# List arithmetic of groups 16 to 103 on GpSimd and ScalarE, another warm-up of TensorE, and two chunks projected ahead of group 0

### What is the reference?

```python
edge_index = jnp.stack([src, dst])
rel_vec = rel_emb[clip(edge_type, 0, 63)]
msg = (x[src] + rel_vec) @ W_msg.T + b_msg
agg = segment_sum(msg, dst) / max(degree, 1)
x = layernorm(x + x @ W_self.T + b_self + agg)

def sage_conv(x, W_l, W_r, b):
    return segment_mean(x[src], dst) @ W_l.T + b + x @ W_r.T
h = swish(sage_conv(x, W1_l, W1_r, b1))
x = layernorm(x + sage_conv(h, W2_l, W2_r, b2))
```

### What was edited?

The arithmetic of the lists of groups 16 to 103 moves: VectorE keeps the block numbers, the comparison for the next node, the next block and the second row; GpSimd makes the rest as 32-bit integers in four more lists, from the clipping of the bases to the placed offsets; ScalarE casts three of the results to fp16 (`halve`, behind groups 9, 12 and 14). In the prologue the order of the list operations for groups 0 to 15 is another, the first of them waits for the first-destination list alone, VectorE zeroes part of the one-hot slots first, and TensorE runs nine unread products of those zeros in place of five of the counting row. Chunks 0 and 1 are projected ahead of group 0, every later chunk one group earlier, and the transfer of the node features is cut into four pieces in place of three.

```diff
-PROJECTED = (-1, 0, 1, 2, 3, 4, 5)
+PROJECTED = (-1, -1, 0, 1, 2, 3, 4)
-CUTS = (0, 1, 3, 7)
+CUTS = (0, 1, 2, 4, 7)
+HALVED = (9, 12, 14)
-UNREAD = 5
+UNREAD = 9
...
+            pool.wait_ge(constants, 16)
+            pool.wait_ge(dst_in[1], 32)
+            pool.wait_ge(base_ready, 1)
+            nc.gpsimd.tensor_scalar(base_i[:, some], by_tile(first_i)[:, some, 0], 0, LAST_BASE,
+                                    ALU.max, ALU.min).then_inc(base_ready, 1)
+            pool.wait_ge(base_ready, 2)
+            nc.gpsimd.tensor_tensor(of(start_i), of(first_i), bases, ALU.subtract
+                                    ).then_inc(whole_step, 1)
+            nc.gpsimd.tensor_tensor(of(from_i), of(dst_i), bases, ALU.subtract
+                                    ).then_inc(whole_step, 1)
+            pool.wait_ge(whole_step, 1)
+            pool.wait_ge(place_ready, 1)
+            nc.gpsimd.tensor_scalar(place_i[:, span], of(start_i), 0, MOST_SHIFT,
+                                    ALU.max, ALU.min).then_inc(place_ready, 1)
+            pool.wait_ge(block_found, 1)
+            nc.gpsimd.tensor_scalar(of(aft_i), of(block_i), HALVES[1].start, None, ALU.is_ge
+                                    ).then_inc(whole_step, 1)
+            nc.gpsimd.tensor_scalar(of(row_i), of(block_i), P, None, ALU.mult
+                                    ).then_inc(whole_step, 1)
+            pool.wait_ge(whole_step, 4)
+            nc.gpsimd.tensor_tensor(of(row_i), of(src_i), of(row_i), ALU.subtract
+                                    ).then_inc(whole_step, 1)
+            pool.wait_ge(place_ready, 2)
+            nc.gpsimd.tensor_tensor(of(offset_i), of(from_i), place_i[:, span], ALU.subtract
+                                    ).then_inc(whole_step, 1)
+            pool.wait_ge(whole_step, 6)
+            nc.gpsimd.tensor_scalar(of(placed_i), of(offset_i), FORE, None, ALU.mult
+                                    ).then_inc(whole_step, 1)
+            nc.gpsimd.tensor_scalar(of(lead_i), of(offset_i), -FORE * (TILE_W - 1), None, ALU.add
+                                    ).then_inc(whole_step, 1)
+            pool.wait_ge(whole_step, 7)
+            nc.gpsimd.tensor_tensor(of(placed_i), of(placed_i), of(block_i), ALU.add
+                                    ).then_inc(whole_step, 1)
+            pool.wait_ge(whole_step, 8)
+            nc.gpsimd.tensor_tensor(of(lead_i), of(lead_i), of(aft_i), ALU.mult
+                                    ).then_inc(whole_step, 1)
+            pool.wait_ge(whole_step, 10)
+            nc.gpsimd.tensor_tensor(of(placed_i), of(placed_i), of(lead_i), ALU.subtract
+                                    ).then_inc(whole_step, 1)
...
+            def halve(step):
+                span = slice(FIRST, GROUPS)
+                pairs = slice(FIRST * PAIRS, GROUPS * PAIRS)
+                act.wait_ge(whole_step, (2, 5, 11)[step])
+                if step == 1:
+                    nc.scalar.copy(edge_row[:, pairs, 1, :],
+                                   row_i.rearrange("p (h t) -> p h t", t=PAIR)[:, pairs]
+                                   ).then_inc(halved, 1)
+                else:
+                    to, made = ((edge[:, FROM_BASE, :], from_i), (edge[:, PLACED, :], placed_i)
+                                )[step // 2]
+                    nc.scalar.copy(by_tile(to)[:, span], by_tile(made)[:, span]
+                                   ).then_inc(halved, 1)
...
             high_bits(0)
+            high_bits(1)
...
+                if group in HALVED:
+                    halve(HALVED.index(group))
...
-            pe.wait_ge(constants, 2)
+            pe.wait_ge(zeroed, 1)
+            zeros = hot[:, 0, 0, TYPE_AT:TYPE_AT + REL_ROW, :].rearrange("p c t -> p (c t)")
             for _ in range(UNREAD):
-                nc.tensor.matmul(ps[:, OWN_BANKS[0], :], iota[:, 0:P // PAIR, :],
-                                 iota[:, 0:CHUNK // PAIR, :], start=True, stop=False,
-                                 skip_group_check=True)
+                nc.tensor.matmul(ps[:, OWN_BANKS[0], :], zeros,
+                                 zeros.unsqueeze(1).to_broadcast([P, CHUNK // P, P]),
+                                 start=True, stop=False, skip_group_check=True)
...
                 if group == 0:
                     project(0)
+                    project(1)
...
+            for slot in range(SLOTS):
+                memset = nc.vector.memset(hot[:, slot, :, TYPE_AT:TYPE_AT + REL_ROW, :], 0.0)
+                if slot == 0:
+                    memset.then_inc(zeroed, 1)
...
-            dve.wait_ge(dst_in[0], 32)
+            dve.wait_ge(first_in, 16)
...
                 if group == FIRST:
-                    dve.wait_ge(prep, ready_made(1)["moved"])
+                    dve.wait_ge(halved, 3)
+                    dve.wait_ge(prep, 1 + STEPS + 3)
...
                 if group == 8:
-                    dve.wait_ge(dst_in[1], 32)
-                    find_base(1, other_span)
-                if group == 9:
-                    dve.wait_ge(base_ready, 2)
-                    find_start(1, other_span)
-                    find_from_base(1, other_span)
-                elif group == 10:
-                    find_place(1, other_span)
-                    find_next_node(1, other_span)
+                    dve.wait_ge(src_in[1], 16)
+                    nc.vector.tensor_scalar(
+                        by_tile(block_i)[:, other_span], by_tile(src_i)[:, other_span],
+                        P.bit_length() - 1, None, ALU.arith_shift_right
+                        ).then_inc(block_found, 1)
                 elif group == 11:
-                    find_block(1, other_span)
-                    find_aft(1, other_span)
+                    find_next_node(other_span)
                 elif group == 12:
-                    find_offset(1, other_span)
+                    find_next_block(other_span)
                 elif group == 13:
-                    find_row(1, other_span)
-                elif group == 14:
-                    find_placed(1, other_span)
-                    find_lead(1, other_span)
-                    find_next_block(1, other_span)
-                elif group == 15:
-                    find_second_row(1, other_span)
-                    find_moved(1, other_span)
+                    find_second_row(other_span)
```

More of the change, by code:

```diff
@@ L251, in gnn_program @@
         lists = whole.bitcast(I32).rearrange("p (b w) -> p b w", b=BLOCKS)
-        src_i, dst_i, type_i, block_i, first_i, start_i, offset_i, aft_i = (
-            lists[:, block, WIDTH // 2 - TILES:WIDTH // 2] for block in range(8))
+        (src_i, dst_i, type_i, block_i, first_i, start_i, offset_i, aft_i, from_i, row_i, placed_i,
+         lead_i) = (lists[:, block, WIDTH // 2 - TILES:WIDTH // 2] for block in range(12))
         later = hot[:, 0:2].rearrange("p s h c t -> p (s h c t)").bitcast(F32)
@@ L364, in dense_rows @@
             return ps[:, dense_bank(q), 0:tiles_of(q) * D].rearrange("p (t d) -> p t d", d=D)
+        first_in = sem("first_in")
         dst_in = [sem(f"dst_in{k}") for k in range(2)]
@@ L377, in gnn_program @@
         type_step = sem("type_step")
+        zeroed = sem("zeroed")
         cleared = sem("cleared")
@@ L381, in gnn_program @@
         place_ready = sem("place_ready")
+        whole_step = sem("whole_step")
+        block_found = sem("block_found")
+        halved = sem("halved")
         x_hi = sem("x_hi")
@@ L834, in _, with of @@
             nc.gpsimd.memset(marks[:, REL_ROW:P], 1.0).then_inc(constants, 1)
+            span = slice(FIRST, GROUPS)
+            some = slice(FIRST + 1, GROUPS)
+            def of(listed):
+                return by_tile(listed)[:, span]
+            bases = base_i[:, span].unsqueeze(2).to_broadcast([P, GROUPS - FIRST, GROUP])
+            pool.wait_ge(constants, 16)
[3 more added lines that the diff above has]
+                                    ALU.max, ALU.min).then_inc(base_ready, 1)
@@ L840, in _ @@
             act.dma_start(first_i[:, begun], first_dst[begun].partition_broadcast(P)
-                          ).then_inc(dst_in[0], 16)
+                          ).then_inc(first_in, 16)
             act.dma_start(type_i[:, LISTED[0]], type_t[:, LISTED[0]]).then_inc(type_in[0], 16)
@@ L1257, in _ @@
         def _(dve):
+            for slot in range(SLOTS):
+                memset = nc.vector.memset(hot[:, slot, :, TYPE_AT:TYPE_AT + REL_ROW, :], 0.0)
+                if slot == 0:
+                    memset.then_inc(zeroed, 1)
             nc.vector.memset(next_node[:, GROUPS - 1:GROUPS], 0.0)
             nc.vector.memset(next_block[:, GROUPS - 1:GROUPS], 0.0)
-            for slot in range(SLOTS):
-                nc.vector.memset(hot[:, slot, :, TYPE_AT:TYPE_AT + REL_ROW, :], 0.0)
             for bank in range(2 * RING):
@@ L1282, in inner, with find_base, find_start, find_from_base @@
                 return slice(span.start, min(span.stop, early))
```

(83 more changed lines are left out.)

### What does the profiler show before the change?

The page is one execution under the profiler, slowest core; times in us unless marked ns, Lnnn a source line. Parts: engine busy times, 40 slices in busy tenths (PEclk is TensorE's granted clock), DMA queues, the critical chain, the costliest instruction groups (busy, mean ns, idle before and its releaser), DMA issues.

```text
span 326.3 us, 10255 instructions
## 1 busy us (share of the span) xinstructions
PE 314.8 (96%) x3878; PEld 241.9 (74%) x3878; DVE 230.4 (71%) x588; ACT 166.8 (51%) x370; POOL 5.0 (2%) x20
## 2 busy tenths in 40 slices
PE   4999899999999999999999999999999999999993
PEld 2999899999999999999964554554564555545672
DVE  7999999999999999998687844403408236235254
ACT  2878577889788798798622331221232401201211
POOL 6000000000000000000000000000000000000000
PEclk9999999999999999999999999999999999999997
DMA  6300000000000000000021111111011112221111
GB/s 218 115 3 2 2 2 12 2 4 10 3 4 9 3 5 7 6 7 3 21 53 21 25 26 28 27 21 28 10 24 24 26 45 43 52 52 35 26 46 38
DMA packets 22087, 8.88 MB, mean 27 GB/s; under 512 B 16671, under 2 KB 21652, under 8 KB 22036
## 3 DMA queue, kind: packets, MB, share of 16 engines
q1 hardware_dynamic: 21748, 8.10, 10.2%
q10 hardware_dynamic: 288, 0.07, 0.1%
HBM read 3.02 MB, written 1.60 MB: 14 GB/s over the span
## 4 chain that ended last, share of the span: by engine, by line
PE 86%; DVE 10%; issue 0%; ACT 0%; DVEq 0%
PE ps L1117 40%; PE ps L1095 20%; PE ps L1015 16%; PE ps L1190 4%; PE ps L1171 4%; DVE hot L1436 3%; DVE hot L1428 2%; PE ps L1022 2%; DVE table L1446 1%; PE ps L1032 1%; PE ps L1052 0%; DVE window_hot L1418 0%; DVE next_hot L1413 0%; DVE stats L1547 0%; PE ps L1131 0%
## 5 line engine op out<-in xcount | busy, mean ns | idle before, releaser
L1117 PE MATMUL ps<-counts,table 128*128 128x512 f16 (+3 forms) x785 | 134.0, 329 | 0.0
L953 ACT CAST counts<-ps 128x494 f32 x208 | 107.4, 574 | 25.1 <-PE ps L1015 24.1
L1117 PEld LDWEIGHTS ps<-counts,table 128*128 128x128 f16 x785 | 63.9, 97 | 65.1 <-issue 0.4
L1015 PE MATMUL ps<-hot 128*128 128x143 f16 (+1 forms) x832 | 86.7, 226 | 1.5 <-DVE hot L1436 1.0
L1095 PE MATMUL ps<-table,counts 128*128 128x128 f16 x1200 | 81.9, 218 | 0.0
L1015 PEld LDWEIGHTS ps<-hot 128*128 128x128 f16 x832 | 69.1, 98 | 3.8 <-DVE hot L1436 2.0
L1436 DVE TENSOR_TENSOR hot<-iota,edges 128x1100 f16<-128x1100 f16 x104 | 71.1, 725 | 0.0
L1095 PEld LDWEIGHTS ps<-table,counts 128*128 128x128 f16 x1200 | 67.8, 97 | 0.0
L1022 PE MATMUL ps<-window_hot,hot 128*128 128x19 f16 x416 | 57.2, 181 | 0.0
L1428 DVE TENSOR_TENSOR hot<-iota,edge_rows 128x1536 f16<-128x1536 f16 (+1 forms) x53 | 49.8, 940 | 3.0 <-PE ps L1052 2.3
L1022 PEld LDWEIGHTS ps<-window_hot,hot 128*128 128x128 f16 x416 | 39.8, 98 | 0.1
(11 more groups left out here) (133 smaller groups left out, 216.0 us busy)
## 6 DMA issues: line engine op xcount, KB each, us to landing
edge_rows<-table SPq DMA_TRANSPOSE x54, 2.3
table<-x_turned SPq DMA_DIRECT2D x1, 832.0 KB, 7.4
out<-new_first SPq DMA_DIRECT2D x3, 256.0 KB, 2.6
table<-x_turned SPq DMA_DIRECT2D x1, 512.0 KB, 4.7
out<-hot SPq DMA_DIRECT2D x2, 256.0 KB
window_hot<-table SPq DMA_TRANSPOSE x23, 2.4
iota<-table SPq DMA_TRANSPOSE x21, 2.3
counts<-counts SPq DMA_DIRECT2D x6, 53.0 KB
```

The lines of the kernel that those rows point to most:

```text
L953: nc.scalar.copy(A[:, HALVES[half], bass.ds(bases[group % 8], GROUP_W)], window(group, half).rearrange("p w b -> p b w")).then_inc(copied[ ...
L1015: return nc.tensor.matmul(window(group, half)[:, at[t], :], row(tiles[t], LOW_AT, P), blocks_of(tiles[t], half), start=group == half == t ...
L1117: last = nc.tensor.matmul(ps[:, sums_bank(q), 0:nodes], table[:, b, which, :], A[:, b, at:at + nodes], start=b == which == 0, stop=b + 1 = ...
```

### How fast was the old version?

| what | value |
|---|---|
| time, median of 3 runs | 327.61 us |
| profiled execution, its own time | 328.19 us |
| its span in the profile | 326.3 us |
| TensorE (PE) busy | 314.8 us, 96% of the span |
| VectorE (DVE) busy | 230.4 us, 71% |
| ScalarE (ACT) busy | 166.8 us, 51% |
| GpSimd (POOL) busy | 5.0 us, 2% |
| mean granted clock of TensorE | 0.994 |

### What did the forecast say?

VectorE and TensorE were taken to set the pace up to group 16, TensorE alone behind it. VectorE's relief 1.3 plus prologue 0.8 gave 2.1 us, less 0.3 for casts: 1.8 us, so 325.8 us, range 324.4 to 328.3.

### Did it help?

Change in run time: +1.0%.

The changed kernel took 330.54 us (median of 4 runs, 329.72 to 333.75) against 327.67 us before: a ratio of 1.0102, 95% interval 1.0069 to 1.0136. It is slower by 2.9 us. The profiled execution took 330.47 us with a span of 328.3 us (before: 328.19 and 326.3 us).

What follows compares the result with a forecast made beforehand.

Steps and rivals of the forecast that it cites:

- The relief of VectorE: Up to group 16: 3.5 us leave VectorE's chain, of which TensorE can use its idle 1.3 us between 20 and 40 us.
- The way to the other side: Ahead of group 16: GpSimd's nine operations, doubled, end at 40 us, TensorE waits, near 330.5 us; chance of slower 0.18.
- The waits for the casts: ScalarE between 20 and 40 us, busy 8.2 of 10 us: three casts more give back an estimated 0.3 us.
- The prologue: Before group 0: nine unread products bring TensorE to 2.4 GHz, chunks 0 and 1 end at 8.9 us, gaining 0.8 us.
- What held: Behind group 16: TensorE alone sets the end, with no gap, so what is won ahead should stay won.

### Why was the prediction wrong?

The main cause: while GpSimd works on the lists, VectorE's own instructions take up to some three times their time (one took 0.98 in place of 0.31 us), and the 4.15 us that they lose ahead of group 16 are more than the 3.7 us that the move took off VectorE; two waits for ScalarE's casts add 3.17 us. With the same kinds of operations put on GpSimd beside the kernel before, read by nobody, the time rose from 327.8 to 333.4 us, and VectorE's pair of one-hot instructions took 2.86 us in place of 1.36 us. That run takes nothing off VectorE and adds no wait on it, so the 5.6 us are the price of GpSimd's presence alone. With the block list found earlier and both waits for casts gone, the changed kernel still took 329.9 us.

- **The relief of VectorE.** The prediction took nine operations of 0.43 and 0.26 us, 3.5 us, off VectorE, and had TensorE use 1.3 us of them. The operations did leave, 3.7 us with the clipping of the bases. But the step took the rest of VectorE's chain as unchanged, and here it failed: the remaining instructions grew by 4.15 us ahead of group 16, and two waits for ScalarE's casts added 3.17 us. Group 16's one-hots came at 37.47 in place of 34.57 us, and the kernel took 330.5 in place of 327.7 us.
- **The way to the other side.** The prediction named one way to a loss, at 330.5 us. That time is the one measured, but by luck: its mechanism is only half of what happened. It put a doubling on GpSimd: nine operations of about 1 us, doubled, would end at 40 us and TensorE would wait for them. GpSimd's operations do take 0.8 to 1.1 us unhindered, and the nine took from 23.66 to 36.9 us. But a late GpSimd was not what cost the time: in the changed kernel ScalarE's last cast waited for it for 0.40 us, and with the block list found some 7 us earlier GpSimd ended at 28.2 us, and the kernel took 332.3 us, not less. The doubling that counts is VectorE's own, and it was left out of the sum.
- **Why it was to be seen.** VectorE has hardly a free moment between 7 and 36 us in the trace before, and most of that are operations with two inputs in SBUF. The Trainium skill, "SBUF — State Buffer", section "SBUF: two separate sides", says that VectorE, in an operation with two SBUF inputs, and GpSimd, in one that reads SBUF, take a shared pair of ports as an exclusive lock, held for a whole instruction, with the other one fully blocked. The traces agree that both sides lose: the same GpSimd comparison took 3.40 us in the midst of VectorE's one-hots and 1.10 us elsewhere, and VectorE's pair 2.83 us and 1.36 us. By that rule an operation with one of its inputs in PSUM is left alone; VectorE's low-bits operations, which read one input from PSUM and one from SBUF, took 1.27 us for two beside GpSimd, with the block list found early, and 1.28 us before. But the runs don't show a full block each time: with the unread operations on GpSimd, two of VectorE's operations with two SBUF inputs kept their 0.25 and 0.30 us beside one of GpSimd's. They show the lengthening; that the ports are behind it was not tested by itself, and one SBUF input was no safeguard: with the unread operations, three of VectorE's list operations with one input took 0.61, 0.47 and 0.52 us in place of 0.33 to 0.34.
- **The waits for the casts.** The prediction charged 0.3 us for ScalarE's three casts of list results to fp16, as busy time. What they cost is their place in ScalarE's order: a cast behind the copies of groups 12 and 14 can't come before TensorE has counted these groups and ScalarE has copied them, and VectorE, which runs some groups ahead, has to wait for them. With the block list early, and the casts moved from behind groups 9, 12 and 14 to behind 8, 10 and 12, both waits (2.1 and 1.6 us) went, and the time fell from 332.3 to 329.9 us. It stayed over that of before, as the stretch stayed.
- **The prologue.** The prediction gave TensorE 0.8 us by a full clock for chunk 0 and one projection less behind group 0. In the profile of the whole change TensorE was even 1.8 us ahead at group 0, but it then waited for VectorE (1.4 us idle between 12 and 20 us), which sets the pace in these groups and was itself lengthened there by 1.2 us beside GpSimd. With the prologue alone the time was unchanged (ratio 1.0006, 0.9996 to 1.0015). There the two projections took 3.75 us, against 2.02 us in the profile of the whole change, so the nine products don't always leave TensorE at full speed; why they do so in one run and not in another is open. The slow projections are read from their lengths alone: the profile shows a granted clock of 1.00 there too, as it does before the change, where chunk 0 took 2.05 us.
- **What held.** TensorE sets the end from group 16 on, with no gap behind its start up to 140 us in both traces, and what was lost ahead of it stayed lost: group 16 started 2.9 us later, and the time rose by 2.9 us.

What the move would be worth without the hindrance was not tried.

### What carries over to other kernels?

Work moved from a busy VectorE to an idle GpSimd isn't free for VectorE: price the move by what GpSimd's work does to the instructions that stay, not only by those that leave. Here, with nothing taken off VectorE, 17.8 us of GpSimd's operations lengthened a full VectorE, most of whose instructions read two inputs from SBUF, by 5.4 us. A run with GpSimd's operations added and read by nobody measures this price. And an operation put into the order of an engine that follows the pace setter makes the pace setter wait for its followers, so its place in that order counts more than its length.

### What did the runs show of the hardware that was not expected?

VectorE and GpSimd hinder each other, in both directions: a GpSimd comparison on 352 elements a partition took 1.10 us where it began beside an operation of VectorE that reads PSUM, and 3.40 us where VectorE's one-hots ran without a gap; a pair of these one-hots took 1.36 us there, and 2.83 us later, beside other operations of GpSimd.

With the block list found early and the casts behind groups 8, 10 and 12, TensorE idled for 1.3 us of a 2 us stretch and ran the next 4 us at a granted clock of 0.54 and 0.61, near the lower of its two levels, 1.2 GHz; there a short wait cost more than its length. Such a wait did not always bring the clock down: in the whole change TensorE waited 1.60 us at a stretch, and 2.03 us in the run with operations on GpSimd that nobody reads, and its granted clock stayed at 1.00 behind both. What decides between the two was not found.
